# Small k stack ahead of the shift rows in the DMA queue's program

## The edit

In SyncE's program the three copies of the small k stack of `prep` move from behind the two shift rows of `new` to ahead of them. Each copy keeps its wait: the small stack's for the hi and the mid part of k, the rows' for the shift.

```diff
                 if prep.exists():
                     small_stack("q", qsm, Q_PARTS, 0, prep)
                     small_stack("q", qsm, Q_PARTS, 1, prep)
-                if new.exists():
-                    shift_rows(new, 0)
                 if prep.exists():
                     small_stack("k", ksm, K_PARTS, 0, prep)
                     small_stack("k", ksm, K_PARTS, 1, prep)
+                if new.exists():
+                    shift_rows(new, 0)
                 if fed.exists():
```

## What the kernel has to compute

```python
def xattn(x, ctx):                       # x is layer-normed, ctx is not
    q, k, v = heads(x @ Wq + bq), heads(ctx @ Wk + bk), heads(ctx @ Wv + bv)
    attn = softmax(einsum('bhqd,bhkd->bhqk', q, k) * 16 ** -0.5)
    return merge(einsum('bhqk,bhkd->bhqd', attn, v)) @ Wo + bo
def ffn(x):
    scale = max(act_scale, 1e-5)
    x_dq = clip(round(x / scale), -127, 127) * scale
    return einsum('bsi,oi->bso', x_dq, ternary_weight - 1.0) + bias
x = x + xattn(layernorm(x), ctx)
x = x + ffn(layernorm(x))
```

## Baseline

| | before |
|---|---|
| median of 3 runs | 234.92 us (231.21 to 235.08) |
| profiled execution, its own time | 234.74 us |
| its span in the trace | 233.0 us |
| busy: TensorE, VectorE, ScalarE, GpSimd | 84%, 74%, 57%, 50% |
| the DMA queue's share of 16 engines | 70.7% |
| chain that ended last: PE, DMA, SyncE issues (SPq), DVE | 43%, 19%, 14%, 11% |
| of it the copies ksm<-kp, their kind of issue (L333), qst<-shift_lo | 13%, 7%, 4% |
| ksm<-kp: copies, KB each, median us from issue to landing | 24, 128.0, 4.2 |

### Its profile

One profiled execution on the slowest core, in us unless ns is written; L12 is line 12 of the kernel. 1 busy time (PEld: TensorE's weight loads), 2 busy tenths in 40 slices (PEclk: granted clock), 3 DMA queues, 4 the chain that ended last, 5 costly groups with the idle time before them and its releaser, 6 DMA issues.

```text
span 233.0 us, 5244 instructions
## 1 busy us (share of the span) xinstructions
PE 196.8 (84%) x1667; PEld 137.3 (59%) x1667; DVE 172.8 (74%) x409; ACT 132.0 (57%) x283; POOL 116.3 (50%) x125
## 2 busy tenths in 40 slices
PE   6773985899599976999699969997999779888981
PEld 2541762576367754787278647865787557545540
DVE  5881778557938883899589978988999598764573
ACT  2621331586348842886188638864986467697111
POOL 6758159126532584447562758276647612340530
PEclk9998598899859997999799999999999999999997
DMA  5999928979982999494699387957997576100111
GB/s 168 324 290 167 176 53 110 147 116 110 158 86 54 120 110 147 64 108 112 148 106 133 74 185 115 129 112 163 125 108 125 124 131 74 45 1 3 45 45 45
DMA packets 29954, 27.11 MB, mean 116 GB/s; under 512 B 3568, under 2 KB 29936, under 8 KB 29936
## 3 DMA queue, kind: packets, MB, share of 16 engines
q1 hardware_dynamic: 29936, 26.89, 70.7%
HBM read 5.77 MB, written 2.10 MB: 34 GB/s over the span
## 4 chain that ended last, share of the span: by engine, by line
PE 43%; DMA 19%; SPq 14%; DVE 11%; ACT 6%; issue 5%; POOL 1%; DVEq 0%; ACTq 0%; POOLq 0%
DMA ksm<-kp 13%; PE ps_m L908 9%; SPq L333 7%; PE ps_s L880 7%; PE ps_t L896 7%; PE ps_m L830 5%; PE ps_m L840 5%; DMA qst<-shift_lo 4%; PE ps_m L926 4%; DVE qp L656 2%; SPq L346 2%; SPq L341 2%; DMA bk_s<-in_bk 2%; PE ps_m L868 2%; PE ps_m L918 2%
## 5 line engine op out<-in xcount | busy, mean ns | idle before, releaser
L669 DVE TENSOR_REDUCE negmax<-ps_s 128x2 f32<-128x512 f32 x128 | 84.9, 683 | 34.2 <-PE ps_s L880 33.9
L592 ACT ACTIVATE probs<-ps_t 128x512 f32<-128x512 f32 x128 | 74.2, 592 | 47.2 <-PE ps_t L896 46.9
L880 PE MATMUL ps_s<-ksm,qsm 112*128 112x256 bf16 x256 | 51.2, 286 | 16.1 <-DMA ksm<-kp 14.4
L896 PE MATMUL ps_t<-qst,kst 98*128 98x256 bf16 x256 | 50.7, 281 | 5.2 <-DMA qst<-shift_lo 4.3
L880 PEld LDWEIGHTS ps_s<-ksm,qsm 112*128 112x128 bf16 x256 | 25.0, 102 | 23.8 <-issue 11.7
L908 PE MATMUL ps_m<-probs,vx 128*32 128x256 f32 x512 | 36.7, 407 | 1.2 <-ACT probs L592 1.1
L896 PEld LDWEIGHTS ps_t<-qst,kst 98*128 98x128 bf16 x256 | 19.6, 99 | 24.4 <-issue 14.1
L418 POOL TENSOR_TENSOR rstd<-ve,half_neg 128x2 f32<-128x2 f32 x16 | 11.1, 696 | 37.1 <-DVE ve L609 37.1
L908 PEld LDWEIGHTS ps_m<-probs,vx 128*32 128x32 f32 x512 | 14.1, 113 | 14.7 <-issue 8.9
L445 POOL TENSOR_TENSOR onT_t<-onT,onT_cut 128x512 fp32r<-128x512 f32 x7 | 9.0, 1280 | 27.1 <-DVE onT_cut L624 27.1
L439 POOL TENSOR_TENSOR ctx_t<-ctx_s,ctx_cut 128x512 fp32r<-128x512 f32 x8 | 10.2, 1275 | 24.2 <-DVE ctx_cut L624 24.2
(11 more groups left out here) (105 smaller groups left out, 362.5 us busy)
## 6 DMA issues: line engine op xcount, KB each, us to landing
qst<-qp SPq DMA_DIRECT2D x48, 128.0 KB, 5.5
kst<-kp SPq DMA_DIRECT2D x48, 128.0 KB, 4.9
qsm<-qp SPq DMA_DIRECT2D x24, 128.0 KB, 4.3
ksm<-kp SPq DMA_DIRECT2D x24, 128.0 KB, 4.2
ctx_s<-in_ctxT SPq DMA_DIRECT2D x8, 256.0 KB, 4.7
out<-x_s SPq DMA_DIRECT2D x7, 256.0 KB, 2.2
x_s<-in_x SPq DMA_DIRECT2D x1, 1536.0 KB, 9.1
x_s<-in_x SPq DMA_DIRECT2D x2, 256.0 KB, 3.5
```

Of the source, the lines that this page charges most:

```text
L592: nc.scalar.activation(probs[:, s % RING, :], ps_t[s % 2][:].rearrange("p k q -> p (k q)"), ACT.Exp, scale=SCALE).then_inc(exp_done, 1)
L669: nc.vector.tensor_reduce(negmax[:, h // TURN, s, h % TURN:h % TURN + 2], scored[:], axis=AX.X, op=ALU.max, negate=True).then_inc(s_read, 1)
L880: last = nc.tensor.matmul(ps_s[filled_bank][:, j, :], qsm[b.par][0:SMALL_ROWS, h, s * P:(s + 1) * P], ksm[b.par][0:SMALL_ROWS, h, :], star ...
L896: last = nc.tensor.matmul(ps_t[h % 2][:, k, :], kst[b.par][0:STACK, h, k * P:(k + 1) * P], qst[b.par][0:STACK, h, :], start=True, stop=True)
```

## Forecast, written ahead of the run

The last copy's arrival was taken to set each batch boundary. Seven exposures (2.1 us) and about 1.9 us in the first batch, less slack, gave 2 to 4 us; 3 on 234.92 made 238.0 us, between 233.0 and 241.5.

## Measured

The kernel now needs 2.2% more time.

| | before | after |
|---|---|---|
| median (range, runs) | 233.30 us (231.21 to 235.08, 10) | 238.78 us (235.64 to 240.16, 10) |
| ratio | | 1.0223, 95% interval 1.0169 to 1.0278 |
| profiled execution, its own time | 234.74 us | 240.15 us |
| its span | 233.0 us | 238.4 us |
| mean granted TensorE clock of the profiled execution | 0.942 | 0.941 |

The kernel became slower by 2.2%: 0.0223 x 233.3 = 5.2 us, 3.9 to 6.5 us by the interval; the medians are 5.5 us apart. Ratios here leave out disturbed executions, so they can differ from the ratio of two medians. The interval spans 2%: the loss is clear, but not whether it is above 2%.

A forecast was written before the change was run, and what follows sets the result against it.

The forecast's parts named there:

- The last issue still goes out at the same time, and its arrival sets the boundary: At a batch boundary: last issue still at about 109.4 us, landing about 113.45, scores at about 114.0 instead of 113.80.
- The rival: shift rows landing as soon as the k stack, 10 us won: At seven boundaries the 4 KB shift rows land with the small k stack, winning 1.46 us each: 225 us; over 2% faster: 0.1.
- 0.2 to 0.5 us a batch, say 0.3, seven times: 2.1 us: At batch boundaries, shifted scores run behind the wait that used to hide them, costing 0.3 us each, 2.1 us in total.
- About 1.9 us in the first batch: In the first batch, shift rows on the chain are issued about 1.9 us later, making the scores about 1.9 us later.
- Less what slack behind takes back: Slack behind the first batch's later scores recovers an unstated part; losses together 2 to 4 us, taken as 3.

## Afterwards

### Why the change made the kernel slower

The change put the three copies of the small k stack ahead of the two shift rows in the queue's program. The prediction was 238.0 us, between 233.0 and 241.5; measured were 238.78 us, a ratio of 1.0223 (1.0169 to 1.0278) or 5.2 us. The direction and the path held: the last issue sets a boundary whichever copy it is, and the first boundary pays most. The size of the first boundary's term did not hold. That 238.0 lies 0.8 us from 238.78 is luck: a forecast loss of 3 us was added to 234.92 us, the median of three runs, and the loss was 5.2 us on 233.30 us, the median of ten, so two errors, 1.6 us too high and 2.2 us too low, nearly cancelled.

**The main cause is the first boundary, where the shift rows are on the chain.** There the changed order issued them 4.66 us after the first small q copy in place of 1.90 us, and the scores began 2.74 us later (12.77 us in place of 10.03 us). With the new order at that boundary alone the kernel took 235.21 us against 232.67 us, 1.0157 (1.0064 to 1.0250), 3.7 us by this ratio and 2.5 us by the medians. A loss spread evenly over the boundaries would have been below 1.004 there. And with TensorE asking for the small k stack first, so that the matmuls on zeros that keep its clock up no longer stood behind the shift rows, that batch went from 22.94 us back to 19.44 us (20.19 us before), although the rows left as late; with the old order in the queue and the same edit on TensorE it took 19.52 us.

- *The last issue still goes out at the same time, and its arrival sets the boundary.* Right. At the boundary whose rows the prediction read, the forecast counted from the first small q copy was 5.63 us for the last issue and 9.73 us for its landing; the profile after has the last issue at 5.66 us and TensorE's release at 9.68 us. A small transfer issued late did not land much faster there: the last shift row, 4 KB, took 3.97 us, where the last 128 KB copy of k took 4.21 us before. But the scores, forecast 0.2 us later at this boundary, came 0.18 us earlier: they began 0.22 us behind the shifted scores, not 0.4 to 0.6 us.
- *The rival: shift rows landing as soon as the k stack, 10 us won.* It did not come about, and that is not the rows alone. The k stack itself hardly lands earlier: its copies' median from issue to landing rose from 4.2 to 5.2 us, so of 1.1 to 1.6 us of earlier issue at the later boundaries about 1 us was given back in the queue. With k asked for first on TensorE, the k stack released it at best 0.5 us earlier than before, and the rows released TensorE 1.03 us behind the k stack at the second boundary (62.21 and 61.18 us) and about as far behind at the third; at the four after that they were in when the shifted scores followed, 0.22 to 0.31 us behind. The Trainium skill, *DMA: Bandwidth & Descriptors*, section "Queues, rings and completion order", says that each DMA engine consumes one queue's descriptors in ring order and that a transfer's semaphore update lands only after that engine's earlier writes. By that rule the small rows cannot be reported ahead of the k copies' writes on the same engines; the 1.03 us of the second boundary are in line with it, though the rows were issued later too, so the trace is no test of it.
- *0.2 to 0.5 us a batch, say 0.3, seven times: 2.1 us.* There are six such boundaries behind the first, not seven. The sum is about right, on a wide interval: with the new order at all boundaries but the first the kernel took 234.69 us, 1.0103 (1.0004 to 1.0201), 2.4 us. How it comes about stays open. It is not an even exposure of the shifted scores: in the profiles the attention matmuls started 0.8 to 1.2 us later at the second boundary and 0.2 to 0.3 us later at the last one, against no loss at the fourth. At the second boundary the last shift row landed 5.39 us after its issue, where the last copy of k had taken 4.98 us. Asking for k first on TensorE did not win this part back: the ratio stayed at 1.0121.
- *About 1.9 us in the first batch.* **This is the step that was mis-sized: the shift rows went out 2.76 us later.** The term counted the three issues that moved ahead (1.84 us) and left out the wait that moved with them. The queue's program is in order, so the shift rows now also wait for the hi part of k, for 0.92 us, while VectorE takes a row maximum (0.67 us) and casts k (0.40 us). In the old order no pause shows there, as the two shift issues filled the same time; what gives it away is the end of the cast, 34.98 us, 0.9 us behind the last small q copy's issue.
- *"Less what slack behind takes back": 3 taken out of 2 to 4.* No slack showed within that batch, but the near match of 2.76 us of later issue and 2.74 us at the scores is partly chance: TensorE was released 2.46 us later, and its matmuls on zeros took 0.30 us longer at a lower clock. The batch was 2.75 us longer (22.94 against 20.19 us). Behind it nothing can be read: from the second boundary to the end two profiles with the same order took 174.94 and 180.56 us. The first boundary's 2.75 us and the 2.4 us of the others come to the measured 5.2 us; with intervals this wide that sum is no proof.
- *The clock.* It doesn't explain the difference by its mean: 0.942 and 0.941 in the two profiled executions. In the first batch it was 0.92 before and 0.85 after, but of the 2.74 us at the scores only the 0.30 us above is slower matmuls. Whether a longer stall has a share in the later boundaries' 2.4 us stays open: with stalls shortened by matmuls on zeros, new order and old order had medians of 231.13 and 231.01 us, closer than their spreads let one read, while the profiles' boundaries still differed by 1.3 us in all.

### What to carry to other kernels

In a queue whose program is in order, moving a transfer ahead moves its wait ahead too, so charge whatever now stands behind it with both the issues (1.84 us here) and the wait (0.92 us), and look for the place, here the first boundary, where that one is on the chain. Such a wait can be hidden in the old trace behind other issues: look at when its producer ends. When two arrivals are both needed, the order of their issue shifts the wait from one to the other; here the queue gave back about 1 us of 1.1 to 1.6 us of earlier issue as a longer landing. Work that does not need the late arrival belongs ahead of the wait for it: at the first boundary that took the batch from 22.94 to 19.44 us.

### What the hardware showed that was not expected

- Two stalls of TensorE of the same length in one execution were followed by different clocks. In the profile before, a wait of 2.08 us ended at 113.80 us, the granted clock of the next 2.4 us was 0.50, the lower of its two levels (1.2 GHz), and the 16 attention matmuls took 1.93 us; a wait of 2.09 us ended at 138.23 us, the clock stayed at 1.00 (2.4 GHz) for the 6.8 us behind it, and they took 1.07 us:
```profile
114.33 1.93 PE L908 MATMUL ps_m<-probs,vx 128*32 128x256 f32 x16
...
138.23 0.39 PE L880 MATMUL ps_s<-ksm,qsm 112*128 112x256 bf16 x2 [2.09 <-DMA ksm<-kp]
138.57 1.07 PE L908 MATMUL ps_m<-probs,vx 128*32 128x256 f32 x16
```
- The fall can also come late, so fast matmuls right behind a stall do not mean that it cost nothing. With the old order in the queue and k asked for first, the attention matmuls behind a wait of 3.39 us still took 1.07 us, but from 66.2 to 69.6 us the granted clock was 0.51:
```profile
64.69 0.39 PE L880 MATMUL ps_s<-ksm,qsm 112*128 112x256 bf16 x2 [3.39 <-DMA ksm<-kp]
...
65.23 1.07 PE L908 MATMUL ps_m<-probs,vx 128*32 128x256 f32 x16
...
66.63 0.64 PE L880 MATMUL ps_s<-ksm,qsm 112*128 112x256 bf16 x2
```
- The start-up differs by itself: TensorE's first wait for `ksm`, in code that no kernel here changed, was 2.99 to 6.91 us long in eight profiles, and moves the whole execution.
- Five matmuls on zeros ahead of the wait at each later boundary brought the kernel with the new order there to a median of 231.13 us and the one with the old order to 231.01 us, against 233.24 us before; their executions spread over 6.8 and 4.6 us. How much of this is the clock is not shown.
